# First mean of a graph network: five target tiles from gathered edge rows, and the tiles summed in another order

## The edit

Tiles 14 to 18 of the first mean are no longer summed over 25 source tiles. Their edges' rows of h are gathered from device memory, 128 edges at a time, and multiplied with one-hots of the edges' targets: 12, 11, 11, 11 and 10 products. For this h is stored to device memory (two stores for each tile), VectorE makes 55 one-hots, and GpSimd issues 55 gathers between its low halves, into 15 buffers. The tiles are summed in `FIRST_ORDER`, where the five lie between others, and `SUMMED` becomes an even rate over the slots. The last transpose of keys moves from slot 128 to slot 112, and the next stage takes the pairs of tiles in the new order.

```diff
-TURNS = (*(72 + BULK * g for g in range(GROUPS - 1)), 128)
+TURNS = (*(72 + BULK * g for g in range(GROUPS - 1)), 112)
+BUILD_FAR = range(FAR, 19)
+FIRST_ORDER = (*range(TILES - 1, 18, -1), 18, 13, 17, 12, 16, 11, 10, 14, 9, 8, 15, *range(7, -1, -1))
+FIRST_TURN = {t: n for n, t in enumerate(FIRST_ORDER)}
+UNITS = [LISTS[t - FAR] if t in BUILD_FAR else TILES for t in FIRST_ORDER]
+UPTO = [0, *itertools.accumulate(UNITS)]
 def summing():
-    marks = [0, STOP[1] + 5] + [STOP[t] + 5 for t in range(2, TILES)]
-    share = [0, 0] + [TILES * (TILES - 1) * (t - 1) / (TILES - 2) for t in range(2, TILES)]
+    whole, begin = UPTO[-2], STOP[0] + 5
     out = []
     for s in range(SLOTS):
-        n = max(m for m, at in enumerate(marks) if at <= s)
-        part = (s - marks[n]) / (marks[n + 1] - marks[n]) if n + 1 < len(marks) else 0
-        upto = share[n] + part * (share[min(n + 1, TILES - 1)] - share[n])
-        out.append(min(TILES * sum(stop + 5 <= s for stop in STOP), round(upto)))
+        ready = 0
+        while ready < TILES and (FIRST_ORDER[ready] in BUILD_FAR or STOP[ORDER.index(FIRST_ORDER[ready])] + 5 <= s):
+            ready += 1
+        out.append(min(UPTO[ready], max(0, round(whole * (s - begin) / (SLOTS - begin)))))
     return out
...
+BACK1_STEPS = [(m, b) for m in sorted(range(PAIRS), key=lambda m: FIRST_OF[m]) for b in range(2)]
+FIRST_PACE = (0, 0, 0, 5, 5, 5, 3, 6, 2, 6, 2, 6, 6, 3, 6) + (0,) * (TILES - 15)
...
# the build, SyncE
+        for i in range(TILES):
+            sp.wait_ge(h_low, i + 1)
+            for a, b in ((0, 112), (112, P)):
+                sp.dma_start(d["pairs"][P * i + a:P * i + b, :], k.pairA[a:b, i, :]).then_inc(pairs_stored, 16)
         sp.wait_ge(h_out, 16 * BATCH)
...
# the build, GpSimd
-        for t, i in enumerate(ORDER):
+        for t in range(TILES):
+            at = sum(FIRST_PACE[:t])
+            for q, n, s in waiting[at:at + FIRST_PACE[t]]:
+                if n == 0:
+                    pool.wait_ge(indexed, 4)
+                    pool.wait_ge(pairs_stored, 32 * TILES)
+                wait_past(pool, far_used, max(HOME[n][1] + 1, VISITS[q - 3].stop if q >= 3 else 0))
+                g.indirect_dma_start(first_rows[HOME[n][0]], None, d["pairs"], bass.IndirectOffsetOnAxis(ap=k.far_src[:, s:s + 1], axis=0)
+                                     ).then_inc(landing(far_in, q)[0], 16)
...
             pool.wait_ge(hi, t + 1)
             g.tensor_tensor(pair[:, FEAT:2 * FEAT], k.t[t % 2], pair[:, 0:FEAT], ALU.subtract).then_inc(lo, 1)
...
# the build, VectorE
+        def make_hots(t):
+            visit = VISITS[VISIT[-1, FIRST_ORDER[t]]]
+            for n, s in zip(range(visit.start, visit.stop), list_of(visit.tile)):
+                wait_past(dve, far_used, n - 15)
+                v.tensor_scalar(far_hots[n % 16], k.far_iota[:, 0:P], k.far_rows[:, 1, s:s + 1], 1.0 / CNT, ALU.is_equal, ALU.mult,
+                                saturate=False).then_inc(far_hot, 1)
...
-            if m == 20:
+            if m == 15:
                 dve.wait_ge(key_out, ALL)
-                v.tensor_copy(k.far_src[:, :], k.far_rows[:, 0, 0:GATHERS])
+                v.tensor_copy(k.far_src[:, :], k.far_rows[:, 0, 0:GATHERS]).then_inc(indexed, 1)
             for t in range(TILES):
-                if (END[t] - 2) // BULK == m:
+                if (STOP[t] + 36) // BULK == m:
                     inverse_degree(t)
+                if FIRST_ORDER[t] in BUILD_FAR and BEGIN[t] // BULK - 1 == m:
+                    make_hots(t)
                 if (END[t] + 14) // BULK == m:
                     combine(t)
...
# the build, TensorE
-        def agg(t, j0, j1):
-            i = ORDER[t]
-            for j in range(j0, j1):
+        def agg(done):
+            t = max(n for n in range(TILES) if UPTO[n] <= done)
+            i, j = FIRST_ORDER[t], done - UPTO[t]
+            if j == 0:
+                wait_past(pe, t_ready, t - 1)
+            if i in BUILD_FAR:
+                q = VISIT[-1, i]
+                n = VISITS[q].start + j
                 if j == 0:
-                    wait_past(pe, t_ready, t - 1)
...
+                    pe.wait_ge(*landing(far_in, q))
+                    pe.wait_ge(far_hot, VISITS[q].stop)
+                last = pe.matmul(k.ps[0:P, 6 + t % 2, :], far_hots[n % 16], first_rows[HOME[n][0]],
+                                 start=(j == 0), stop=(j == UNITS[t] - 1))
+                last.then_inc(far_used, 1)
+                return
```

More of the change, by code:

```diff
@@ L153 @@
 SUMMED = summing()
-BEGIN = [next((s for s in range(SLOTS) if SUMMED[s] > TILES * t), SLOTS) for t in range(TILES)]
-END = [next((s for s in range(SLOTS) if SUMMED[s] >= TILES * (t + 1)), SLOTS + 8) for t in range(TILES)]
+BEGIN = [next((s for s in range(SLOTS) if SUMMED[s] > UPTO[t]), SLOTS) for t in range(TILES)]
+END = [next((s for s in range(SLOTS) if SUMMED[s] >= UPTO[t + 1]), SLOTS + 8) for t in range(TILES)]
 MEAN_GAPS = (6, 2, 2, 2, 2, 2, 2)
@@ L168, in visiting @@
     out = []
-    for stage, order, tiles in ((0, MEAN_ORDER, range(MEAN_FAR, TILES)), (1, GRU_ORDER, range(FAR, TILES - 1))):
+    for stage, order, tiles in ((-1, FIRST_ORDER, BUILD_FAR), (0, MEAN_ORDER, range(MEAN_FAR, TILES)), (1, GRU_ORDER, range(FAR, TILES - 1))):
         for turn, tile in enumerate(order):
@@ L195 @@
 SPOTS = ([TILES] * 10 + [until for until, _ in LATE_PAIRS for _ in range(2)],
-         [TILES] * 9 + list(range(TILES - 1, 5, -1)))
-HOME = {n: home for stage, spots in enumerate(SPOTS) for n, home in housing(stage, spots).items()}
+         [TILES] * 9 + list(range(TILES - 1, 5, -1)),
+         [TILES] * 3 + [min(FIRST_TURN[2 * m], FIRST_TURN[2 * m + 1]) for m in range(6) for _ in range(2)])
+HOME = {n: home for stage, spots in zip((0, 1, -1), SPOTS) for n, home in housing(stage, spots).items()}
 LAST_OF = [max(TURN_OF[t] for t in range(2 * m, min(2 * m + 2, TILES))) for m in range(PAIRS)]
-BACK1_STEPS = [(m, b) for m in range(PAIRS - 1, -1, -1) for b in range(2)]
+FIRST_OF = [max(FIRST_TURN[t] for t in range(2 * m, min(2 * m + 2, TILES))) for m in range(PAIRS)]
+BACK1_STEPS = [(m, b) for m in sorted(range(PAIRS), key=lambda m: FIRST_OF[m]) for b in range(2)]
 BACK2_STEPS = [(m, b) for m in sorted(range(PAIRS), key=lambda m: LAST_OF[m]) for b in range(2)]
@@ L202 @@
 GRU_PACE = (20,) + (5,) * (TILES - 1)
+FIRST_PACE = (0, 0, 0, 5, 5, 5, 3, 6, 2, 6, 2, 6, 6, 3, 6) + (0,) * (TILES - 15)
+FIRST_LISTS = sum(LISTS[t - FAR] for t in BUILD_FAR)
 DH = FEAT // HEADS
@@ L561, in half_pair, with landing @@
     return k.pairB_all[:, 2 * m + b, :] if 2 * m + b < TILES else k.pairX
+def landing(far_in, q):
+    return far_in[q % len(far_in)], 16 * sum(v.stop - v.start for v in VISITS[q % len(far_in):q + 1:len(far_in)])
 def move_mean(k, sp, t, tile, landed):
@@ L634, in landed @@
     def landed(q):
-        return far_in[q % len(far_in)], 16 * sum(v.stop - v.start for v in VISITS[q % len(far_in):q + 1:len(far_in)])
+        return landing(far_in, q)
     def hot_known(tile):
-        return F["hot"], sum(LISTS[t - FAR] for t in HOT_ORDER[:HOT_ORDER.index(tile) + 1])
+        return F["hot"], FIRST_LISTS + sum(LISTS[t - FAR] for t in HOT_ORDER[:HOT_ORDER.index(tile) + 1])
     def sems(prefix, names):
@@ L651, in main @@
     kept = [k.sem(f"back1_kept{n}") for n in range(4)]
-    M = sems("mean2_", "acc aw t hi lo voted stored")
-    F = sems("far_", "hot used")
-    far_in = [nc.alloc_semaphore(name=f"far_in{n}") for n in range(3)]
+    M = sems("mean2_", "acc aw t hi lo voted")
+    M["stored"] = built["stored"]
+    F = {"hot": built["far_hot"], "used": built["far_used"]}
+    far_in = built["far_in"]
     B = sems("back2_", "acc copied product read bias x var rstd nmr h hi lo")
@@ L805, in sync @@
             sp.wait_ge(built["lo"], t + 1)
-            move_mean(k, sp, t, ORDER[t], built["moved"])
+            move_mean(k, sp, t, FIRST_ORDER[t], built["moved"])
         keep(0)
@@ L914, in rest @@
             pool.wait_ge(sem, value - 16 * (VISITS[q].stop - n - 1))
-        pool.wait_ge(M["stored"], 32 * TILES)
+        pool.wait_ge(M["stored"], 2 * 32 * TILES)
         for one in gathers(0):
@@ L920, in gpsimd @@
             deviation(i, k.st[i % 2], B, "var", "rstd", "nmr")
-        pool.wait_ge(M["stored"], 2 * 32 * TILES)
+        pool.wait_ge(M["stored"], 3 * 32 * TILES)
         pool.wait_ge(indexed, 64)
@@ L966, in back1 @@
                 if p == 0 and c == 0 and n % 2 == 0:
-                    wait_moved(pe, built["moved"], ORDER.index(2 * BACK1_STEPS[n][0]))
+                    wait_moved(pe, built["moved"], FIRST_OF[BACK1_STEPS[n][0]])
                 last = back_sums(pe, 4 + p % 2, p, c, BACK1_STEPS[n], n == 0, n == 2 * PAIRS - 1)
@@ L1793, in build @@
     moved = [k.sem(f"build_moved{n}") for n in range(2)]
+    far_hot, far_used, pairs_stored = k.sem("far_hot"), k.sem("far_used"), k.sem("pairs_stored")
+    far_in = [nc.alloc_semaphore(name=f"far_in{n}") for n in range(3)]
```

(54 more changed lines are left out.)

## The computation

```python
dst = jnp.minimum((3125 * jax.random.uniform(...) ** 2.0).astype(jnp.int32), 99999)
_o = jnp.argsort(dst, stable=True); src = src[_o]; dst = dst[_o]
...
def _hconv(x, W, b, src, dst, n):
    xt = x @ W
    ...
    m = jax.ops.segment_sum(xt[src], dst, num_segments=n) * Binv[:, None]      # the mean over a target's edges
    out = jax.ops.segment_sum(m[dst], src, num_segments=n) * Dinv[:, None]
    return out + b
...
h = jnp.maximum(_layernorm(x, axis=-1), 0.0)
x = x + _L0_gnn_ref(h, ...)      # _hconv twice: mean 1, back 1, mean 2, back 2
...                              # then a GRU cell, a graph convolution, an attention
```

## Where the time went without the edit

| what | value |
|---|---|
| median of 3 runs | 1197.29 us |
| the profiled execution: its time, its span | 1201.47 us, 1199.3 us |
| PE busy (TensorE matmul) | 1114.5 us, 93% |
| DVE busy (VectorE) | 662.7 us, 55% |
| ACT busy (ScalarE) | 403.2 us, 34% |
| POOL busy (GpSimd) | 366.4 us, 31% |
| line 2200, the products of the first mean | 625, started between 52.9 and 283.5 us |
| granted TensorE clock, mean | 0.983 |

### Its profile

How to read it: one execution, slowest core, us unless ns; L and a number is a source line. 1 busy time by engine, 2 the same in 40 slices (tenths; PEclk the granted TensorE clock), 3 DMA queues, 4 the chain that set the end, 5 groups by cost and what they waited for, 6 DMA issues and landing times.

```text
span 1199.3 us, 22386 instructions
## 1 busy us (share of the span) xinstructions
PE 1114.5 (93%) x8799; PEld 871.1 (73%) x8799; DVE 662.7 (55%) x1938; ACT 403.2 (34%) x860; POOL 366.4 (31%) x550
## 2 busy tenths in 40 slices
PE   1699999999999999999999999999999999999980
PEld 0456666677888886667888888776777677989970
DVE  7967456684555647521445542265555666545566
ACT  3746655436656531221121121131223221221124
POOL 7830010021000004753111112665657112465210
PEclk9989999999999999999999999999999999999995
DMA  4210010005789754533454543333334220122003
GB/s 161 92 50 19 15 27 19 15 14 135 187 184 189 167 132 125 153 112 108 162 183 155 165 146 106 100 121 98 112 100 128 88 90 23 47 57 62 24 10 108
DMA packets 114247, 119.55 MB, mean 100 GB/s; under 512 B 55016, under 2 KB 92771, under 8 KB 114126
## 3 DMA queue, kind: packets, MB, share of 16 engines
q1 hardware_dynamic: 94844, 77.59, 23.3%
q0 software_dynamic: 12032, 27.45, 8.0%
q10 hardware_dynamic: 7262, 13.04, 3.2%
HBM read 65.31 MB, written 35.50 MB: 84 GB/s over the span
## 4 chain that ended last, share of the span: by engine, by line
PE 84%; DVE 7%; POOL 4%; issue 2%; ACT 1%; DMA 1%; SPq 0%; DVEq 0%; ACTq 0%; POOLq 0%
PE ps L595 22%; PE ps L554 16%; PE ps L2200 12%; PE ps L982 8%; PE ps L2224 4%; PE ps L953 4%; PE ps L1086 3%; PE ps L1088 3%; PE ps L1010 2%; PE ps L1112 2%; PE ps L1092 2%; PE ps L1090 2%; POOL pairA L1902 2%; PE ps L995 1%; PE ps L1136 1%
## 5 line engine op out<-in xcount | busy, mean ns | idle before, releaser
L595 PE MATMUL ps<-big,pairB 128*128 128x250 fp8e4 (+1 forms) x2600 | 285.9, 267 | 3.8 <-issue 3.4
L595 PEld LDWEIGHTS ps<-big,pairB 128*128 128x128 f16 x2600 | 246.2, 98 | 34.4 <-issue 4.7
L2200 PE MATMUL ps<-pairA,adj 125*125 125x512 f16 x625 | 208.0, 406 | 0.0
L886 POOL TENSOR_TENSOR st<-st,mhalf 125x1 f32<-125x1 f32 x100 | 63.4, 634 | 327.9 <-DVE st L1561 326.4
L554 PE MATMUL ps<-adj,pairB 125*128 125x250 fp8e4 (+1 forms) x1300 | 146.3, 267 | 1.2 <-DVE pairB L1623 1.2
L554 PEld LDWEIGHTS ps<-adj,pairB 125*128 125x128 f16 x1300 | 123.3, 99 | 15.6 <-DVE pairB L1623 1.5
L2137 ACT ACTIVATE adj<-ps 125x450 fp8e4<-125x450 f32 (+6 forms) x191 | 97.3, 518 | 102.7 <-PE ps L2226 102.2
L2226 PEld LDWEIGHTS ps<-wih 128*128 128x128 bf16 x615 | 84.6, 144 | 51.7 <-issue 1.1
L2226 PE MATMUL ps<-wih 128*128 128x7 bf16 (+5 forms) x615 | 101.6, 178 | 0.0
L982 PE MATMUL ps<-pairA,adj 125*125 125x512 f16 x450 | 98.4, 379 | 0.0
L982 PEld LDWEIGHTS ps<-pairA,adj 125*125 125x125 fp8e4 x450 | 61.5, 137 | 35.3
(11 more groups left out here) (338 smaller groups left out, 1815.5 us busy)
## 6 DMA issues: line engine op xcount, KB each, us to landing
t_adjTp<-big SPq DMA_DIRECT2D x25, 416.0 KB, 4.2
big<-t_adjTp ACTq DMA_DIRECT2D x25, 416.0 KB, 4.2
pairB<-xin SPq DMA_DIRECT2D x98, 64.0 KB, 2.0
t_pairs<-pairA SPq DMA_DIRECT2D x50, 112.0 KB
t_xh<-work SPq DMA_DIRECT2D x13, 256.0 KB
pairB<-in_x SPq DMA_DIRECT2D x5, 640.0 KB, 9.7
t_h0p<-pairB SPq DMA_DIRECT2D x5, 640.0 KB, 2.9
work<-t_xh SPq DMA_DIRECT2D x25, 128.0 KB, 3.0
```

The source lines that it names most:

```text
L595: last = pe.matmul(out, half_pair(k, m, b)[:, FEAT * part + 128 * c:FEAT * part + 128 * (c + 1)], slots[:, s:s + n, m, 0:P, b], start=star ...
L886: g.tensor_tensor(st[:, 9:10], st[:, 8:9], k.mhalf[:, 0:1], ALU.pow).then_inc(S[rstd], 1)
L2200: last = pe.matmul(k.ps[0:P, 6 + t % 2, :], k.adj[:, j, PITCH * i:PITCH * i + P], k.pairA[:, j, :], start=(j == 0), stop=(j == TILES - 1))
```

## Measured

Change in run time: +2.8%.

The changed kernel takes 1231.75 us (1229.6 to 1235.19, 8 runs) against 1197.18 us (1196.24 to 1200.42, 8 runs) for the kernel before: a ratio of 1.0285, 95% interval 1.0269 to 1.0301, so 34.6 us slower. The profiled execution took 1229.8 us with a span of 1228.1 us, 28.8 us longer than the span before. The last product of the first mean starts at 310.1 us instead of 283.5 us, so 26.6 us of that difference arise in the build.

The account below looks back on a forecast made before the run. The build was taken as TensorE-bound after early setup; 70 fewer products are worth 15.1 us, not fully reached. Reaching slot 128 earlier saves about 10 us, less about 3 us of costs: net 7 us, 1190.3 us, range 1182 to 1199.

Parts of the forecast that it names:

- The build is bound by TensorE: In the build, once the early setup is through: TensorE is busy without a gap from 90 us on.
- the price: TensorE's products in the build: 0.216 us each, so 70 fewer are worth 15.1 us if TensorE stays the limit throughout.
- The whole gain must come from reaching slot 128 of the build earlier: Build: 455 products remain behind slot 128 before and 457 after; reaching it earlier saves about 10 us.
- The step: Build, slot 72 to 128: VectorE's own work counts, about 23 us from about 80 us, so slot 128 at 103 to 105 us.
- One-hots, a sinking clock and short waits for gathers: Costs set against the gain: 55 one-hots on VectorE, a clock that may sink, short gather waits, about 3 us together.
- the way to slower: Build: late gathers stop TensorE 4 us before each of five tiles, 20 us lost against 10 gained, 1207 us; slower 0.16.
- The stages behind start from the build's last tile: Behind the build, which ends at about 284 us: the following stages start from its last tile.

## Looking back

### Why the prediction was wrong

The prediction was 1190.3 us, 7 us faster, with 0.66 for faster; measured were 1231.75 us, 34.6 us slower. The main cause is that the gathered rows come too late: TensorE stands 3.7, 6.9 and 14.5 us in front of the products of tiles 17, 16 and 14, 25.1 us in all, and works at 1.2 GHz for 3 to 5 us behind each, about 6.2 us more. With the gathers alone left out (TensorE multiplying rows that lie on the chip) the kernel took 1199.5 us, 32 us less; with all gathers kept and only asked for earlier it took 1207.6 us, 24 us less.

- The build is bound by TensorE, its products are worth 0.216 us each, 70 fewer are 15.1 us: the price is read rightly from its row (50 products in 10.79 us), and the prediction said that it would not be reached in full.
- The whole gain must come from reaching slot 128 of the build earlier, as 457 products remain behind it where 455 did: right. But slot 128 was to come at 103 to 105 us instead of 114.5 us. TensorE was ready for it at 105.0 us, stood 3.5 us for VectorE's one-hots and began it at 108.5 us, where the kernel before began it at 114.6 us: a gain of 6.0 us and not 10. The step counted VectorE's work from slot 72 on as 23 us, and it was 27.7 us (80.9 to 108.5 us). In it VectorE's 7 us of work on the key words, from which the one-hots are made, begin only at 100.1 us, behind the last transpose of keys, now at slot 112, which TensorE starts at 98.9 us.
- One-hots, a sinking clock and short waits for gathers cost about 3 us together: this term failed, and with it the sign. The waits for gathers alone were 25.1 us. The mechanism stood in the prediction as the way to slower: gathers that go out only behind the low half of an earlier tile, 0.98 us each to issue. Of the five tiles three stood, for 8.4 us on average where 4 us was taken for each of five. The 20 us assumed there became 31 us with the clock, the gain of 10 us became 6 us, and so the 1207 us of that way to slower were too few as well.
- What made the third wait the longest was in no part of the prediction: four copies that fill spare partitions, issued by another engine between the gathers. With these copies behind the gathers the wait fell from 14.5 to 7.5 us and the time by 6.2 us, to 1225.5 us. A GpSimd subtraction of 4.28 us, otherwise 0.67 us, stood in front of the last gathers with the copies in either place, and is up to 3.6 us of what was left.
- The chance of slower, 0.16, was too low. A sum would have warned: three to six gathers and a landing are 6 to 9 us behind a low half, and the 25 products with the slots between two gathered tiles take about 9 us. But VectorE takes up a tile only behind the bulk of one-hots that holds the 14th slot past its end, and in the trace of the changed kernel the low half of tile 18 came 6.5 us after its last product (134.4 to 140.9 us). That leaves 3 us for 6 us of gathers, and TensorE stood 3.7 us.
- The stages behind start from the build's last tile: a gain in the build was passed on only in part. Without gathers, stores of h and early keys the last product came 5.5 us earlier than before, and the first product of the second mean 1.8 us earlier. These are single profiled executions, and why the stage between took longer stays open.

The sum of the build: 6.0 us gained by slot 128, 1.7 us of clock behind the wait in front of it, 25.1 us of waits for gathers, 6.2 us of clock behind those, together 27.0 us; the last product moved by 26.6 us.

Why nothing was gained even without the gathers: the even rate takes products out of the time before 120 us, in which VectorE's keys and one-hots hold up the slots, and puts them where TensorE has no time to spare. In the kernel before, with all its 625 products, the even rate alone cost 9 us. Without the gathers slot 128 began at 111.2 us, only 3.4 us earlier than before; TensorE stood 3.4 us in front of it, and half clock behind that took about 1.7 us. In that trace the edge rows also landed 3.7 us later than before. When the stores of h and the early keys were left out as well, the build ended 5.5 us earlier than before, and the kernel took 1197.2 us, 0.2% below the kernel before on the same chip. A rate that did the first six tiles early and then paused for 50 slots brought nothing. How much the 55 one-hots take, with VectorE busy for 26 of 30 us behind slot 128, stays open, and whether a rate without such a pause would keep more of the 15.1 us was not tried.

The Trainium skill, "Perfetto Trace Analysis", section "DMA Instruction — SWDGE (GPSIMD)", says that the profiled end of such a DMA is the end of its descriptors and not that of the data. The trace agrees: after the last needed gather had ended in the profile, TensorE waited 1.9 us more for tile 17 (145.67 to 147.54 us) and 8.9 us for tile 14 (199.49 to 208.42 us). The Trainium skill, "DMA: Bandwidth & Descriptors", section "Issuing engines are not separate DMA queues", says that DMAs of all issuing engines interleave on the same 16 DMA engines. The traces agree: with SyncE's four copies moved away, the 8.9 us became 1.9 us (201.31 to 203.22 us).

### What to carry to other kernels

A gather that replaces resident operands has a deadline: write down, for each, the event behind which it is issued, the issue time of those before it and the landing, and compare that with the work that lies in front of its first reader; a short wait can cost more than its length, as here 3.7 us of standing cost about 1.6 us more at half clock. Before counting saved products as saved time, look in which stretch they are missing: here 15.1 us of them were taken where VectorE set the pace, and without the gathers the kernel was no faster. And look for unrelated large copies that are issued into the stretch in which small gathers must land.

### What the runs showed of the hardware

- Behind a wait of only 3.7 us TensorE worked at the lower clock: the granted clock was 0.69 in the microsecond of the restart at 147.5 us, 0.50 in the next two, and 1.00 again from 151 us on.
- Behind the wait of 3.5 us in front of slot 128 the granted clock was still 1.00 at the restart at 108.5 us, and 0.50 from 109.8 to 113.2 us, with TensorE busy again.
- Issues of gathers of 128 rows of 1 KB follow each other every 1.25 us at the closest on GpSimd (0.95 us busy, 0.30 us between), and the last one's data is there about 1.9 us behind its profiled end. Four copies of three rows of 20,000 bytes each, among them, made it 8.9 us.
- One GpSimd subtraction of 125x256 took 4.28 us instead of 0.67 us while VectorE ran without a pause from 185.9 to 193.7 us; it ended at 194.27 us. It did the same in the kernel with the copies moved, and the kernel before had one of 4.47 us at 250.98 us. The Trainium skill, "SBUF — State Buffer", section "SBUF: two separate sides", says that the two engines share a port pair as an exclusive lock held for a whole instruction, where VectorE's instruction has two inputs in SBUF and GpSimd's reads SBUF. Both hold here, but VectorE's instructions are 0.3 to 0.7 us long, so several in a row would have had to hold it, and no run separated that.
- With the fifty stores of h the DMA share between 60 and 75 us was 0.61 to 0.80 (the changed kernel and the one without gathers), where it was 0.18 to 0.31 before. The edge rows took 3.17, 4.36, 4.78, 5.88 and 5.95 us to land in five traces with the stores, and 2.90, 2.99 and 4.77 us in three without: that the stores delay them is not shown.
